# Three attention blocks with value features stationary and probabilities moving

### Which function is being tuned?

```python
# a_: 16 heads of 64
sim = jnp.einsum('bhid,bhjd->bhij', q, k)
sim = jnp.tanh(sim / SOFTCLAMP) * SOFTCLAMP
attn = jax.nn.softmax(sim * DIM_HEAD ** (-0.5), axis=-1)
out = jnp.einsum('bhij,bhjd->bhid', attn, v)
out = out.transpose(0, 2, 1, 3).reshape(b, n, HEADS * DIM_HEAD) @ Wo
# f_: 4 heads of 32
attn = jax.nn.softmax(jnp.einsum('bhsd,btd->bhst', Q, Kc) * scale, axis=-1)
out = jnp.einsum('bhst,btd->bhsd', attn, Vc).transpose(0, 2, 1, 3).reshape(B, S, d) @ Wo.T
# l_: one head of 128
theta = BASE_THETA + K_DOP * jax.nn.sigmoid(qk) + K_NOR * jnp.tanh(qk) + K_SERO * jax.nn.relu(qk)
out = jnp.einsum('bst,btd->bsd', jax.nn.softmax(theta, axis=-1), v)
out = jnp.einsum('bsd,ed->bse', out, Wo) + bo
```

### What does the change do?

The value features become the stationary operand and the probabilities move (256 columns), so that outputs come with features on the partitions, ready for the projection; the turns of the outputs (`a_turn_out`, `f_turn_out`, `l_turn_out`) and their copies go. In `a_` and `f_` a second set of matmuls with a matrix of ones as stationary operand gives each sum on all partitions of its head; the reciprocal and the multiplication take 256 elements a partition. In `l_` the exponential's accumulator gives the sums, and the division moves behind the projection.

```diff
-        vx = sb("vx", [P, 2, H, DH + 1])
+        vx = sb("vx", [P, 2, H, DH])
+        ones = sb("ones", [P, DH])
             def a_values(i, g):
-                for qc in range(2):
-                    for e in range(2):
-                        c0 = (qc * 2 + e) * (DH + 1)
-                        for kc in range(2):
-                            last = pe.matmul(bank(A_OUT)[:, c0:c0 + DH + 1], pT[:, g % 3, e, kc, qc * P:qc * P + P],
-                                             vx[:, kc, 2 * j + e, :], start=(kc == 0), stop=(kc == 1))
+                for sums in range(2):
+                    for kc in range(2):
+                        for e in range(2):
+                            last = pe.matmul(bank(A_OUT)[e * DH:e * DH + DH, sums * SEQ:sums * SEQ + SEQ],
+                                             ones[:, :] if sums else vx[:, kc, 2 * j + e, :], pT[:, g % 3, e, kc, :],
+                                             start=(kc == 0), stop=(kc == 1))
-            def a_turn_out(i, t):
-                for j in range(HP):
-                    last = pe.transpose(bank(t % 2 * 2 + j // 4)[:, j % 4 * P:j % 4 * P + P],
-                                        ao[:, t % 2, j * P:j * P + P], ident[:, :])
...
-            def f_values(i, t):
-                for h in range(FH):
-                    for kc in range(2):
-                        last = pe.matmul(bank(f_out_bank(t))[:, h * (FD + 1):(h + 1) * (FD + 1)], fpT[:, t % 2, 2 * h + kc, :],
-                                         fv[:, t // 2 * 2 + kc, :], start=(kc == 0), stop=(kc == 1))
+            def f_values(i, b):
+                for sums in range(2):
+                    for kc in range(2):
+                        for h in range(FH):
+                            last = pe.matmul(bank(f_out_bank(b))[h * FD:h * FD + FD, sums * SEQ:sums * SEQ + SEQ],
+                                             ones[:, 0:FD] if sums else fv[:, 2 * b + kc, :],
+                                             fpT[:, :, 2 * h + kc, :], start=(kc == 0), stop=(kc == 1))
...
             def l_values(i, b):
-                for qc in range(2):
-                    for kc in range(2):
-                        last = pe.matmul(bank(l_bank(b))[:, qc * (D + 1):(qc + 1) * (D + 1)],
-                                         lpT[:, b, 2 * qc + kc, :], lv[:, 2 * b + kc, :], start=(kc == 0), stop=(kc == 1))
+                for kc in range(2):
+                    last = pe.matmul(bank(l_bank(b), SEQ), lv[:, 2 * b + kc, :], lpT[:, b, kc::2, :],
+                                     start=(kc == 0), stop=(kc == 1))
...
             def a_values(i, g):
-                link(chain_a, i, dve.reciprocal(rd_a[:, g % 2, :], o[:, :, DH]))
-                dve.tensor_tensor(ao[:, :, j * P:j * P + P].rearrange("p q (e d) -> p q e d", e=2),
-                                  o[:, :, 0:DH].rearrange("p (q e) d -> p q e d", e=2),
-                                  rd_a[:, g % 2, :].rearrange("p (q e) -> p q e", e=2).unsqueeze(3).broadcast_to([P, 2, 2, DH]),
-                                  ALU.mult).then_inc(o_normed.sem, 1)
+                link(chain_a, i, dve.reciprocal(a_share[:, g % 2, :], o[:, SEQ:2 * SEQ]))
+                dve.tensor_tensor(aoT[:, :, j * P:j * P + P], o[:, 0:SEQ].rearrange("p (t q) -> p t q", t=2),
+                                  a_share[:, g % 2, :].rearrange("p (t q) -> p t q", t=2), ALU.mult)\
+                   .then_inc(o_normed.sem, 1)
...
+                link(chain_b, i, dve.reciprocal(f_share[:, b, :], o[:, SEQ:2 * SEQ]))
+                dve.tensor_tensor(foT[:, b, :], o[:, 0:SEQ], f_share[:, b, :], ALU.mult).then_inc(f_o.sem, 1)
...
                     last = act.activation(lp[:, 2 * b + qc, :], ltheta[:, b, qc * SEQ:qc * SEQ + SEQ], ACT.Exp,
-                                          scale=0.1, bias=nm[:, b, 2 + qc:3 + qc])
+                                          scale=0.1, bias=nm[:, b, 2 + qc:3 + qc],
+                                          accum_out=l_sums[:, 2 * b + qc:2 * b + qc + 1])
...
             def l_out(i):
-                dve.tensor_tensor(xr[:, :, :], xl[:, :, :], bank(B_ONE).rearrange("p (t d) -> p t d", t=T), ALU.add)\
-                   .then_inc(l_x.sem, 1)
+                for t in range(T):
+                    last = dve.scalar_tensor_tensor(xr[:, t, :], rows[:, t, :], l_share[:, t:t + 1], xl[:, t, :],
+                                                    ALU.mult, ALU.add)
```

More of the change, by code:

```diff
@@ L93 @@
     a_qk:0,0,0 a_qk:0,0,1 f_turn_x a_qk:0,1,0 f_project f_scores:0 f_scores:1 a_scale:0,0,0 a_qk:0,1,1
-    f_turn:0 a_v:0 a_scale:0,0,1 f_turn:1 f_scores:2 a_v:1 f_scores:3 f_values:0 a_scale:0,1,0 f_values:1
-    a_pairs:0,0,0 f_turn:2 a_scale:0,1,1 a_pairs:0,0,1 f_turn:3 f_values:2 a_pairs:0,1,0 f_values:3
-    a_pairs:0,1,1 f_turn_out f_out f_norm a_scores:0 a_norm:1 a_scores:1 a_scores:2 m_turn_x:0 a_values:0
+    f_turn:0 a_v:0 a_scale:0,0,1 f_turn:1 f_scores:2 a_v:1 f_scores:3 f_values:0 a_scale:0,1,0
+    a_pairs:0,0,0 f_turn:2 a_scale:0,1,1 a_pairs:0,0,1 f_turn:3 a_pairs:0,1,0 f_values:1
+    a_pairs:0,1,1 f_out f_norm a_scores:0 a_norm:1 a_scores:1 a_scores:2 m_turn_x:0 a_values:0
     m_router:0 m_top_a:0 m_up:0,0 m_top_b:0 a_scores:3 a_values:1 m_up:0,1 a_scores:4 m_top_c:0 m_down:0,0
@@ L99 @@
     a_scores:7 m_down:0,3 a_centre:1 m_up:0,5 a_values:5 m_down:0,4 m_up:0,6 a_values:6 m_down:0,5 m_up:0,7
-    m_down:0,6 m_up:0,8 a_values:7 m_down:0,7 a_turn:1 a_turn_out:0 a_turn_out:1 m_down:0,8 l_norm a_out:0
+    m_down:0,6 m_up:0,8 a_values:7 m_down:0,7 a_turn:1 m_down:0,8 l_norm a_out:0
     a_qk:1,0,0 l_turn_x a_qk:1,0,1 a_qk:1,1,0 l_project a_scale:1,0,0 a_qk:1,1,1 l_scores:0 a_v:2 l_scores:1
     a_v:3 a_pairs:1,0,0 a_scale:1,0,1 l_theta:0 l_exp:0 a_pairs:1,0,1 l_theta:1 a_scale:1,1,0 l_turn:0
-    a_scale:1,1,1 l_exp:1 l_values:0 l_turn:1 a_pairs:1,1,0 l_values:1 a_pairs:1,1,1 l_turn_out l_out
+    a_scale:1,1,1 l_exp:1 l_values:0 l_turn:1 a_pairs:1,1,0 l_values:1 a_pairs:1,1,1 l_out
     a_scores:8 a_scores:9 l_norm2 a_scores:10 m_turn_x:1 a_values:8 m_router:1 m_top_a:1 m_up:1,0
@@ L107 @@
     m_up:1,7 a_scores:15 m_down:1,2 m_up:1,8 a_values:13 m_up:1,9 m_down:1,3 m_up:1,10 m_down:1,4 m_up:1,11
-    a_values:14 m_up:1,12 a_centre:0+ m_down:1,5 m_up:1,13 a_values:15 m_up:1,14 a_turn:0+ a_turn_out:2
-    m_down:1,6 m_up:1,15 a_turn_out:3 a_out:1 b_norm+ m_down:1,7
+    a_values:14 m_up:1,12 a_centre:0+ m_down:1,5 m_up:1,13 a_values:15 m_up:1,14 a_turn:0+ a_out:1
+    b_norm+ m_down:1,6 m_up:1,15 m_down:1,7
 """
@@ L139 @@
 LAST = [step for step in PASS if step[0] == 0]
-CHAIN_A, CHAIN_X, CHAIN_B, CHAIN_N = 24, 4, 37, 2
+CHAIN_A, CHAIN_X, CHAIN_B, CHAIN_N = 24, 4, 34, 2
 def program(nc, x, wr, wf, vec, out):
@@ L190, in program @@
         raw = arena[:, 0:4096].rearrange("p (t n) -> p t n", t=2)
-        ao = raw[:, :, 0:INNER]
+        a_share = raw[:, :, 0:SEQ]
         aoT = raw[:, :, INNER:2 * INNER]
@@ L207, in program @@
         rn = sb("rn", [P, 2, 2 * H])
-        rd_a = sb("rd_a", [P, 2, 4])
         xa = sb("xa", [P, T, D])
@@ L227, in program @@
         touch_b = sb("touch_b", [P, 2])
-        rd = sb("rd", [P, 4])
-        rd_f = sb("rd_f", [P, 2, FH])
+        l_sums = sb("l_sums", [P, T])
+        l_share = sb("l_share", [P, T])
         nm = sb("nm", [P, 2, 4])
@@ L233, in program @@
         fq = sb("fq", [P, N])
-        fv = sb("fv", [P, T, FD + 1])
-        lv = sb("lv", [P, T, D + 1])
+        fv = sb("fv", [P, T, FD])
+        lv = sb("lv", [P, T, D])
         fk = region(0, N)
@@ L238, in program @@
         fpT = region(512, 2048).rearrange("p (s m q) -> p s m q", s=2, m=2 * FH)
-        fo = region(2560, N).rearrange("p (t d) -> p t d", t=T)
-        foT = region(3072, N)
+        f_share = region(2560, N).rearrange("p (b n) -> p b n", b=2)
+        foT = region(3072, N).rearrange("p (b n) -> p b n", b=2)
         lq, lk = region(0, N), region(512, N)
@@ L246, in program @@
         lpT = region(4096, 2 * N).rearrange("p (b m q) -> p b m q", b=2, m=4)
-        lo = region(5120, N).rearrange("p (t d) -> p t d", t=T)
         loT = region(5632, N)
@@ L272, in program @@
         consts_ready = semaphore("consts_ready")
+        ones_ready = semaphore("ones_ready")
         x_loaded = Signal("x_loaded", 32)
@@ L301, in program @@
         o_normed = Signal("o_normed", 2 * HP, before=1)
-        aoT_psum = Signal("aoT_psum", T)
-        aoT_act = Signal("aoT_act", T)
-        aoT_dve = Signal("aoT_dve", T)
         wo_psum = Signal("wo_psum", 2)
@@ L323, in program @@
         f_pT_dve = Signal("f_pT_dve", T)
[L324 to L327, removed]
+        f_o_psum = Signal("f_o_psum", 2)
+        f_o = Signal("f_o", 2)
         f_wo = Signal("f_wo", 1)
@@ L342, in program @@
         l_o_psum = Signal("l_o_psum", 2)
-        l_o = Signal("l_o", 2)
-        l_oT_psum = Signal("l_oT_psum", 1)
-        l_oT = Signal("l_oT", 1)
+        l_oT = Signal("l_oT", 2)
         l_wo = Signal("l_wo", 1)
```

(137 more changed lines are left out.)

3 lines of the change are left out of this document (removed).

### Where does the old version spend its time?

How to read it: one execution, slowest core, us unless ns; L and a number is a source line. 1 busy time by engine, 2 the same in 40 slices (tenths; PEclk the granted TensorE clock), 3 DMA queues, 4 the chain that set the end, 5 groups by cost and what they waited for, 6 DMA issues and landing times.

```text
span 3296.6 us, 49966 instructions
## 1 busy us (share of the span) xinstructions
PE 2966.7 (90%) x19680; PEld 2514.3 (76%) x19680; DVE 2169.4 (66%) x5623; ACT 1461.4 (44%) x2305; POOL 489.2 (15%) x246
## 2 busy tenths in 40 slices
PE   5899999999999999999998999989899998999977
PEld 4677777877777877777877778877777877777765
DVE  4467676676767667676676766667676676767655
ACT  3445454444544344354444544355454354445322
POOL 1211111011111011111011111011111011111000
PEclk8899899898999999899999999999999899999968
DMA  2000000000000000000000000000000000000000
GB/s 96 4 1 2 6 3 6 2 1 6 3 6 3 3 4 2 6 3 6 2 2 6 2 6 3 2 4 3 6 3 6 1 3 6 3 6 1 2 3 4
DMA packets 19400, 19.22 MB, mean 6 GB/s; under 512 B 1120, under 2 KB 17888, under 8 KB 19040
## 3 DMA queue, kind: packets, MB, share of 16 engines
q1 hardware_dynamic: 19168, 16.03, 1.5%
HBM read 11.84 MB, written 4.19 MB: 5 GB/s over the span
## 4 chain that ended last, share of the span: by engine, by line
PE 77%; DVE 10%; ACT 8%; issue 2%; POOL 2%; DMA 0%; SPq 0%; POOLq 0%; DVEq 0%; ACTq 0%
PE PS L480 26%; PE PS L560 14%; PE PS L738 11%; PE PS L546 5%; PE PS L532 5%; PE PS L645 4%; PE PS L580 4%; POOL prs L457 2%; PE PS L570 2%; PE PS L622 2%; PE PS L631 2%; DVE ss L944 1%; ACT arena L821 1%; ACT pT L772 1%; ACT arena L768 1%
## 5 line engine op out<-in xcount | busy, mean ns | idle before, releaser
L891 ACT ACTIVATE arena<-PS 128x512 f32<-128x512 f32 x400 | 238.5, 596 | 662.6 <-PE PS L480 662.2
L560 PEld LDWEIGHTS PS<-vx,pT 128*128 128x128 f32 x4096 | 493.2, 193 | 40.0 <-issue 20.5
L560 PE MATMUL PS<-vx,pT 128*128 128x65 f32 x4096 | 497.6, 275 | 4.8 <-DVE arena L966 3.3
L738 PE MATMUL PS<-WF,arena 128*128 128x128 f32 x3200 | 414.4, 279 | 3.3 <-DVE xr L1180 1.7
L452 POOL TENSOR_TENSOR rn<-ss,half_neg 128x16 f32<-128x16 f32 x128 | 375.3, 2950 | 277.3 <-DVE ss L945 277.3
L738 PEld LDWEIGHTS PS<-WF,arena 128*128 128x128 f32 x3200 | 384.3, 192 | 41.8 <-issue 29.2
L480 PE MATMUL PS<-xTh,WH 128*128 128x512 f32 x864 | 384.7, 445 | 26.1 <-DVE xTh L990 19.9
L1159 DVE SCALAR_TENSOR_TENSOR arena<-arena,PS 128x512 f32<-128x512 f32 x400 | 275.1, 688 | 200.7 <-ACT arena L891 197.5
L457 POOL TENSOR_TENSOR prs<-parg,half_neg 128x8 f32<-128x8 f32 (+1 forms) x64 | 74.6, 1166 | 2090.2 <-DVE parg L1047 969.8
L798 ACT ACTIVATE pT<-PS 128x1024 f32<-128x1024 f32 x256 | 258.4, 1021 | 278.0 <-PE PS L546 276.8
L1180 DVE SCALAR_TENSOR_TENSOR xr<-PS,comb,xr 128x128 f32<-128x128 f32 x1024 | 287.6, 343 | 109.3 <-PE PS L738 108.6
(11 more groups left out here) (150 smaller groups left out, 4595.4 us busy)
## 6 DMA issues: line engine op xcount, KB each, us to landing
xin<-in_x SPq DMA_DIRECT2D x32, 128.0 KB, 2.1
out_x<-xr SPq DMA_DIRECT2D x16, 256.0 KB, 2.3
arena<-in_wr SPq DMA_DIRECT2D x7, 512.0 KB, 6.3
WF<-in_wf SPq DMA_DIRECT2D x1, 2240.0 KB, 14.5
arena<-in_wr SPq DMA_DIRECT2D x2, 578.0 KB, 7.3
arena<-in_wr SPq DMA_DIRECT2D x1, 196.0 KB, 7.7
arena<-in_wr SPq DMA_DIRECT2D x1, 144.0 KB, 6.2
VEC<-in_vec SPq DMA_DIRECT2D x1, 128.0 KB, 3.3
```

Of the source, the lines that this page charges most:

```text
L560: last = pe.matmul(bank(A_OUT)[:, c0:c0 + DH + 1], pT[:, g % 3, e, kc, qc * P:qc * P + P], vx[:, kc, 2 * j + e, :], start=(kc == 0), stop= ...
L738: last = pe.matmul(bank(B_ONE)[:, t * P:t * P + P], hid[:, s % 4, t * P:t * P + P], WF[:, m.down_col(s):m.down_col(s) + D], start=(j == 0) ...
L891: act.activation(th[:, s % 2, :], bank(B_TWO), ACT.Tanh, scale=0.5).then_inc(m.th_ready.sem, 1)
```

### How fast was the old version?

| | before |
|---|---|
| median of 3 runs | 3306.49 us (3296.59 to 3311.56) |
| profiled execution: own time, span | 3298.42 us, 3296.6 us |
| PE busy | 2966.7 us (90%) |
| PE weight load busy | 2514.3 us (76%) |
| DVE busy | 2169.4 us (66%) |
| ACT busy | 1461.4 us (44%) |
| POOL busy | 489.2 us (15%) |
| chain of waits, share of the span | PE 77%, DVE 10%, ACT 8%, issue 2%, POOL 2% |
| mean granted clock of TensorE | 0.948 |

### Faster or slower?

The kernel now needs 4.6% more time.

The median went from 3303.18 us (4 runs) to 3452.31 us (3451.26 to 3459.42, 4 runs): ratio 1.0455, 95% interval 1.0425 to 1.0484, so 4.6% slower.

A forecast was written before the change was run, and what follows sets the result against it. PE was taken as busy throughout the mixture stages, with DVE becoming the limit in the first. Some 12 us a unit lost against 6 gained, about 90 us net over 16 units, gave 3390 us, 2.5% slower, range 3215 to 3570.

The forecast's parts named there:

- The forecast that the reciprocal takes about 8 ns an element, 2.1 us in all: DVE's reciprocal grows from 4 to 256 elements a partition: 1.9 us more for each of 256 pairs, about 490 us.
- The loss of some 12 us a unit from it, 192 us in all: Time lost in the two mixture stages to the longer reciprocals on DVE: some 12 us a unit.
- 8 us in the first mixture and 4 in the second: Split of the DVE loss per unit over the two mixture stages, as waits leave DVE no full use.
- The picture behind it: In the first mixture stage eight reciprocals add 15 us to DVE's 37 in these 50, so DVE becomes the limit.
- TensorE's gain of 100 us: PE's net gain from removed output turns, copies and waits, less dearer values: 6 us a unit, 100 us in all.
- the forecast of 2.1: A head pair's new values on PE: 16 instructions on overlapping column halves, about 2.1 us, some 0.3 us more per pair.
- the 4.2 that halves one after the other were to take: Opposite case for a pair's values on PE: column halves not overlapping, 4.2 us, kernel far over 3600 us.
- 7 us a unit: Removed output turns on PE: 1.75 us for each of two per unit and as much again for the others.
- the sum itself: Whole kernel: some 12 us a unit lost against 6 gained, about 90 us net, 3390 us; slower by over 0.5% 0.65.

### Why was the prediction right, and what it left out?

The kernel became 149 us slower (3303.18 to 3452.31 us), and the two causes are shown by taking each away. Three terms carry the result; they come from two sessions, in which the kernel before took 3297.2 and 3302.0 us, so each is good to some 5 us:

| term | by which runs | us |
|---|---|---|
| turned layout, without the other two | 3302.0 to 3176.2 | -126 |
| reciprocals of 256 elements, old order | 3176.2 to 3361.1 | +185 |
| two steps moved ahead at the unit's end | 3361.1 to 3452.3 | +91 |

Where they lie is told by the stages of a unit, in the mean of 13 whole units of each trace (us):

| kernel | four-head attention | first mixture | attention of layer 1 | second mixture |
|---|---|---|---|---|
| before | 46.1 | 48.7 | 33.6 | 69.8 |
| after | 42.2 | 53.7 | 34.0 | 78.3 |
| after, steps put back | 41.1 | 55.0 | 33.6 | 72.1 |
| after, reciprocals of 4 elements | 40.0 | 49.5 | 34.8 | 77.0 |
| after, both undone | 38.0 | 49.5 | 33.7 | 69.9 |
| before, steps moved | 51.4 | 48.8 | 33.9 | 73.9 |

The main cause is the reciprocal, which went from 4 to 256 elements a partition and from 181 to 1755 ns; cut back to 4 elements, the changed kernel took 3315.6 us. The moved steps are the second; without them it took 3361.1 us, and put alone into the kernel before, with the turn that they need, they cost 144 us.

*The forecast that the reciprocal takes about 8 ns an element, 2.1 us in all.* Right in kind, somewhat high: it took 1755 ns, and a reciprocal of 256 elements added to the old layout took 1757 ns. From 4 to 256 elements that is 1574 ns for 252, about 6.2 ns an element, where the multiplication of 256 elements took 424 ns altogether. Two tiny instructions, 166 ns for 2 elements and 181 ns for 4, gave a slope that held 60 times further out, though 15 ns between two instructions are little to go by. The Trainium skill (page "VectorE: DVE Perf Modes", section "First, the fixed hardware budget") says that a reciprocal is an iterative division with a repeat count of 8; that would fit the price here, but no run shows the repeats: the traces show about 6 times the 1.04 ns an element that lie between a two-operand instruction of 4 elements (162 ns, elsewhere in the kernel before) and the multiplication of 256.

*The loss of some 12 us a unit from it, 192 us in all.* It measured 185 us with the old order. The place was not right, though: the forecast had 8 us in the first mixture and 4 in the second, and beside the old order the long reciprocals cost 5.5 and 2.3 us there, and 3.1 us more in the four-head attention, whose two reciprocals a unit grew too and which the forecast did not count. The picture behind it was not exact either: VectorE did not become the limit of the first mixture stage. There it was busy 45.90 of 53.37 us, 86%, and TensorE 48.86. The loss comes from single waits: in that stage TensorE stands 2.72 us in two waits for the multiplication behind a reciprocal, which frees the bank that the values are written to, and 1.71 us in two more for VectorE to add an expert's output. These 4.43 us are nearly all of the 5.1 us by which the stage grew. The same long reciprocals, added to the old kernel, cost 228 us there, half of their busy time of 449.9 us; the other half did not show in the time, as VectorE had been busy for only 66% of it.

*TensorE's gain of 100 us.* It measured 126 us, but the closeness is luck, as the gain came by another way. The values take 1.90 us for 16 instructions on two halves of the array's columns, below the forecast of 2.1 and far from the 4.2 that halves one after the other were to take, so the halves overlap as the row halves of the scores do (1.06 us for 8). The Trainium skill (page "TensorEngine Tiling (Array Packing)", section "Key Properties") says that tiles can execute their weight loads and matmuls in parallel; the trace agrees, and 32 instructions of the four-head attention, on four column quarters, took 1.91 us, as long as 16 on halves. The forecast had the gain from the missing turns in the mixtures, and reckoned 7 us a unit for them: 1.75 us for each of two and as much again for the others. The 16 instructions of those 1.75 us are two turns of eight, so a unit's turns were half of that, 3.5 us; the whole run had 512 such instructions, 32 a unit:

```profile
L570 PE MATMUL PS<-ident,arena 128*128 128x128 f32 x512 | 66.7, 281 | 0.0
```

In the mixtures no gain is left of it: eight pairs at 0.17 us more eat most of the 1.75 us that a pair of turns took. With both costs taken away, the gain lay in the four-head attention, 38.0 us against 46.1. About 5 us of it are work that went, above all in its values, which kept TensorE busy for 61.9 us of a run in place of 138.6. The other 3 us are clock: in 6 of 13 units of the kernel before this stage ran at a granted clock of 0.76 and took 49.5 us, in the rest at 0.92 to 0.96 and 43 us. The forecast named the turns and copies of the two small attentions, but neither the shorter values nor the clock.

*The step that failed* is the sum itself, which had two terms, TensorE's gain and the reciprocal, and needed three. The diff also moved the projection and the next unit's norm ahead of the last expert, and the prediction spoke of that nowhere. It is worth 91 us here. VectorE then works through the norm, with 1.64 us on GpSimd in between, before it comes to the last expert's products; TensorE waits 5.24 us in each of 16 units and runs the next 16 matmuls in 3.45 us instead of 1.95. In exchange a wait at the start of the next unit all but goes, from 38.3 to 1.3 us in the whole run. With these steps put back the changed kernel took 3361.1 us, 64 us above the kernel before of that session, where the prediction had 90.

Open is why the moved steps cost 91 us beside long reciprocals and 139 to 144 us without them. The stages show where it lies. Beside long reciprocals the moved steps cost 6.1 us in the second mixture and give 1.3 us back in the first; beside short ones they cost 7.1 us in the second mixture and give nothing back. In the kernel before they cost 4.1 us there and 5.3 us in the four-head attention behind it, which ran at a granted clock of 0.77 in 10 of 13 units, where without them 6 units ran at 0.76. That the two delays partly cover each other fits, but was not tried.

### What carries over to other kernels?

When a reduction is replicated so that its result lands where it is wanted, count the elements of every operation that reads it: leaving out the matmuls with ones took 71 us off here, and cutting the reciprocal of 256 copies back to 4 took 137 us. Read the price of an operation by the element from two sizes of it in the trace, and do not take it from another operation of the same width. Count too how many steps a row of the chain holds before multiplying it: here one row was two turns. In a change of layout look at the moved steps too, as a cost of their own: on engines that work in order, a norm put ahead of the last product made TensorE wait for all of it.

### What was not expected of the hardware?

A wait of 5.2 us on TensorE costs more than itself. The granted clock over the next 3.3 to 3.6 us was 0.53 to 0.55, mostly the lower of the two levels (1.2 GHz), and 16 matmuls took 3.45 to 3.65 us instead of 1.95. With the order put back, the wait and the slow stretch both went, and the stage that holds them was at 1.00 again. The wait alone does not account for every slow stretch: the projection ahead of it ran at 0.70, behind a wait of 1.70 us, and took 5.20 us, against 3.58 us with the order put back.

The same stage of the same kernel can run at two clocks within one run: the four-head attention of the kernel before took 42.9 to 43.5 us at 0.92 to 0.96 in 7 of 13 units and 49.5 us at 0.76 in the other 6. Why one unit falls to the one and the next to the other stays open. A single unit is therefore a poor measure of a stage.

Column quarters overlap as freely as halves: 32 fp32 instructions of 256 columns took 1.91 us on four quarters, 16 took 1.90 us on two halves.
